# Two streams on one core: another order in which each engine takes their steps

**Profiler page.** How to read it: one execution, slowest core, us unless ns; L and a number is a source line. 1 busy time by engine, 2 the same in 40 slices (tenths; PEclk the granted TensorE clock), 3 DMA queues, 4 the chain that set the end, 5 groups by cost and what they waited for, 6 DMA issues and landing times.

```text
span 1047.6 us, 17726 instructions
## 1 busy us (share of the span) xinstructions
PE 857.2 (82%) x6440; PEld 493.9 (47%) x6440; DVE 761.8 (73%) x1826; ACT 446.8 (43%) x993; POOL 156.5 (15%) x182
## 2 busy tenths in 40 slices
PE   3677678799888889889776898899988688886996
PEld 1233234433556657457335376433355335552575
DVE  7886687786576782595487665776589895998575
ACT  1662763311322206316442512332278863898332
POOL 1362262210000202001242520000000000000000
PEclk8798698998989999899888999999995566657598
DMA  7100000000000000000000000000000000000000
GB/s 223 48 1 1 0 1 0 2 0 1 1 1 1 2 2 3 1 2 3 2 0 2 0 2 3 1 1 0 1 2 1 0 1 1 1 1 1 1 8 8
DMA packets 3000, 8.54 MB, mean 8 GB/s; under 512 B 1593, under 2 KB 1593, under 8 KB 2721
## 3 DMA queue, kind: packets, MB, share of 16 engines
q1 hardware_dynamic: 2914, 7.41, 2.4%
HBM read 7.08 MB, written 0.34 MB: 7 GB/s over the span
## 4 chain that ended last, share of the span: by engine, by line
PE 49%; DVE 25%; ACT 6%; issue 4%; POOL 1%; DVEq 0%; ACTq 0%; POOLq 0%
PE banks L1687 3%; PE banks L2759 3%; PE banks L2778 3%; PE banks L619 3%; DVE ffn_maxima L1911 2%; PE banks L1301 2%; PE banks L1971 2%; PE banks L1186 2%; PE banks L1845 1%; PE banks L2950 1%; DVE attn_low L3214 1%; PE banks L1529 1%; DVE attn_e L3232 1%; DVE attn_e L3241 1%; DVE xn L1120 1%
## 5 line engine op out<-in xcount | busy, mean ns | idle before, releaser
L599 POOL TENSOR_TENSOR sums<-sums,neg_half 82x4 f32<-82x4 f32 x44 | 44.8, 1029 | 543.4 <-DVE sums L556 543.4
L732 POOL TENSOR_TENSOR mamba_drive<-mamba_spread_b,mamba_dtx 128x328 f32<-128x328 f32 x64 | 56.6, 890 | 58.3 <-ACT mamba_spread_b L890 28.9
L1015 DVE TENSOR_TENSOR_SCAN mamba_state<-banks,mamba_drive 128x328 f32<-128x328 f32 x64 | 53.5, 836 | 12.1 <-ACT banks L898 5.9
L797 PE MATMUL banks<-mamba_prod,p_embed 128*128 128x328 f32 x128 | 50.5, 481 | 3.9 <-DVE mamba_y L1006 3.3
L1998 ACT ACTIVATE ffn_probs<-banks 82x984 f32<-82x984 f32 x32 | 30.6, 983 | 45.3 <-PE banks L1860 45.0
L619 PE MATMUL banks<-p_embed 128*32 128x256 f32 x168 | 46.4, 400 | 0.8 <-ACT mamba_hid L921 0.5
L1687 PE MATMUL banks<-low,xT 128*82 128x512 f32 x64 | 36.5, 711 | 10.4 <-issue 10.4
L2817 ACT ACTIVATE ffn2b_act<-banks 128x328 f32<-128x328 f32 (+1 forms) x44 | 19.4, 444 | 53.5 <-PE banks L2759 53.5
L1911 DVE TENSOR_REDUCE ffn_maxima<-banks 82x4 f32<-82x328 f32 x64 | 38.6, 660 | 3.8 <-PE banks L1872 3.3
L3329 ACT ACT_TABLE_LOAD x23 | 29.5, 1283 | 27.4 <-DVE ffn_z L1232 12.4
L890 ACT ACTIVATE mamba_spread_b<-banks 128x328 f32<-128x328 f32 x64 | 28.3, 442 | 30.0 <-PE banks L768 30.0
(11 more groups left out here) (438 smaller groups left out, 2311.9 us busy)
## 6 DMA issues: line engine op xcount, KB each, us to landing
p_rest<-p_rest_dram SPq DMA_DIRECT2D x1, 2476.0 KB
low<-p_low_rest_dram SPq DMA_DIRECT2D x1, 1524.5 KB
patches<-p_patches_dram SPq DMA_DIRECT2D x3, 288.0 KB, 3.8
p_pairs<-p_pairs_dram SPq DMA_DIRECT2D x1, 514.0 KB
p_scan<-p_scan_dram SPq DMA_DIRECT2D x1, 419.5 KB
p_narrow_rest<-p_narrow_rest_dram SPq DMA_DIRECT2D x1, 381.0 KB
h<-p_text_dram SPq DMA_DIRECT2D x2, 164.0 KB
out_dram<-h SPq DMA_DIRECT2D x4, 82.0 KB
```

The costliest lines, as they stand in the source:

```text
L599: pool.tensor_tensor(sums, sums, half, ALU.pow).then_inc(rstd_ready, 1)
L732: pool.tensor_tensor(drive[:, q % 3, :], spread_b[:, q % 3, :], dtx[:, g, :], ALU.mult).then_inc(drive_ready, 1)
L797: pe.matmul(S[:, 0:COLS], w.ident[:, :], prod[:, q % 3, :], start=(q % QG == 0), stop=(q % QG == QG - 1)).then_inc(y_sum, 1)
L1015: dve.tensor_tensor_scan(state[:, q % 3, :], decay_bank(q), drive[:, q % 3, :], 0.0, ALU.mult, ALU.add).then_inc(scanned, 1)
```

**Old kernel.**

- median of 3 runs: 1051.54 us (1049.32 to 1058.79)
- the profiled execution: 1049.35 us, span 1047.6 us
- TensorE products busy: 857.2 us, 82%
- TensorE weight loads busy: 493.9 us, 47%
- VectorE busy: 761.8 us, 73%
- ScalarE busy: 446.8 us, 43%
- GpSimd busy: 156.5 us, 15%
- granted TensorE clock, mean: 0.862 of full
- chain that ended last: TensorE 49%, VectorE 25%, ScalarE 6%, issue 4%, GpSimd 1%

**Reference program.**

```python
h = _L0_tok_ref(x, L0_tok_W, L0_tok_b)            # 8 x 36 x 64, patches of 16x16x3
h = jnp.concatenate([h, txt], axis=1)             # 8 x 164 x 64
h = h + _L0_attn_ref(_layernorm(h), ...)          # Mamba: conv, scan over 164 tokens, 16 states, small MLP
h = h + _L0_ffn_ref(_layernorm(h), ...)           # 8 experts by a gate
h = h + _L1_attn_ref(_layernorm(h), ...)          # causal linear attention, 8 heads
h = h + _L1_ffn_ref(_layernorm(h), ...)           # 4 heads, gated attention experts, small MLP
h = h + _L2_attn_ref(_layernorm(h), ...)          # attention, 8 heads of 64
h = h + _L2_ffn_ref(_layernorm(h), ...)           # rope attention, then top-2 of 8 experts, 170 wide
h = h + _L3_attn_ref(_layernorm(h), ...)          # attention, 8 heads, sin/cos/exp damping of the weights
h = h + _L3_ffn_ref(_layernorm(h), ...)           # top-2 of 8 experts, 128 wide, gelu
return h
```

**Modification.** The four tuples of `TURNS` are replaced; nothing else in the file changes. The new table came from a search over orders that was made for a kernel without the products of `spare`; those products stay here. The tuples have 640 entries together where they had 528. Every engine still takes all the steps of each stream in that stream's own order.

Two places of the new table can be read directly. On TensorE the last entries were 61 steps of stream 1 (its attn3), 27 of stream 0 and 29 of stream 1 (ffn3 of each); now, after 48 steps of stream 1, stream 0 gives 1, stream 1 gives 1, stream 0 gives 2, stream 1 gives 11, and then 1, 1, 8, 1, 6, 1, 8, 3, 1, 24 in turn, so that both head transposes of stream 1's ffn3 stand between stream 0's hidden products. On VectorE the last block of each stream was 41 and 51 steps and is 40 and 51.

```diff
 TURNS = {
     "tensor": (
-        12, 1, 52, 1, 44, 4, 4, 1, 1, 57, 1, 44, 2, 6, 1, 1, 4, 1, 15, 18, 14, 1, 5, 1, 12, 12, 1, 5, 1, 12,
-        13, 1, 1, 1, 44, 1, 1, 14, 1, 2, 1, 1, 1, 2, 1, 3, 1, 3, 1, 8, 1, 3, 1, 4, 1, 17, 2, 2, 1, 7, 6, 2, 1,
-        1, 1, 1, 1, 1, 1, 1, 8, 1, 6, 3, 2, 4, 1, 23, 7, 1, 1, 1, 11, 6, 1, 1, 1, 1, 1, 8, 1, 2, 1, 3, 6, 1, 3,
-        1, 3, 1, 15, 1, 6, 1, 30, 1, 5, 26, 1, 36, 1, 5, 5, 1, 1, 1, 61, 5, 1, 1, 1, 61, 27, 29,),
+        4, 1, 2, 1, 102, 4, 4, 1, 1, 56, 1, 45, 2, 1, 1, 6, 4, 1, 14, 1, 1, 16, 1, 1, 15, 1, 3, 1, 12, 9, 1, 3,
+        1, 16, 1, 1, 6, 1, 5, 1, 37, 1, 3, 1, 5, 1, 2, 12, 1, 2, 1, 2, 1, 3, 1, 1, 1, 3, 1, 7, 1, 2, 1, 7, 1,
+        15, 2, 1, 1, 9, 6, 2, 1, 1, 1, 1, 1, 1, 1, 1, 7, 1, 2, 1, 5, 1, 1, 1, 1, 1, 1, 26, 5, 1, 6, 1, 5, 1, 3,
+        4, 1, 2, 1, 2, 1, 9, 1, 2, 1, 1, 6, 1, 3, 1, 3, 1, 17, 1, 4, 1, 12, 1, 20, 1, 2, 2, 1, 12, 1, 5, 1, 44,
+        1, 2, 1, 1, 4, 1, 1, 1, 47, 1, 13, 5, 2, 48, 1, 1, 2, 11, 1, 1, 8, 1, 6, 1, 8, 3, 1, 24,),
     "scalar": (
-        24, 1, 33, 1, 6, 1, 21, 1, 1, 4, 2, 2, 1, 73, 4, 6, 3, 1, 4, 1, 5, 1, 1, 1, 1, 9, 26, 2, 2, 26, 15, 1,
-        3, 2, 29, 12, 5, 2, 1, 2, 1, 4, 1, 4, 1, 1, 2, 11, 3, 8, 9, 1, 2, 2, 3, 1, 3, 1, 3, 1, 2, 1, 2, 3, 1,
-        2, 1, 14, 1, 3, 1, 10, 2, 2, 1, 1, 8, 2, 1, 1, 4, 7, 3, 1, 1, 1, 3, 2, 1, 1, 14, 1, 1, 20, 2, 2, 2, 1,
-        5, 2, 1, 1, 2, 1, 121, 5, 1, 1, 1, 2, 1, 121, 19, 22,),
+        4, 1, 2, 2, 78, 1, 1, 4, 2, 1, 1, 74, 4, 6, 1, 1, 6, 1, 1, 1, 6, 9, 1, 1, 25, 3, 2, 12, 1, 10, 2, 3, 8,
+        1, 4, 1, 2, 1, 23, 1, 5, 2, 1, 1, 1, 8, 5, 1, 1, 3, 1, 1, 1, 6, 1, 1, 1, 1, 1, 9, 1, 1, 1, 1, 1, 8, 7,
+        1, 2, 1, 2, 1, 2, 1, 2, 1, 5, 1, 1, 1, 1, 1, 2, 2, 2, 2, 1, 1, 1, 27, 4, 1, 1, 1, 5, 1, 1, 1, 1, 2, 1,
+        2, 1, 1, 2, 3, 3, 1, 1, 1, 3, 2, 2, 2, 14, 3, 1, 3, 1, 7, 2, 10, 1, 1, 4, 1, 3, 2, 121, 4, 1, 4, 2,
+        121, 8, 1, 10, 1, 1, 20,),
     "vector": (
-        10, 3, 2, 2, 12, 5, 2, 1, 5, 1, 94, 107, 1, 5, 1, 1, 34, 1, 3, 17, 2, 2, 1, 10, 4, 1, 12, 2, 30, 41, 1,
...
-        1, 6, 1, 1, 1, 1, 187, 3, 2, 3, 1, 1, 1, 1, 3, 2, 5, 41, 51,),
+        9, 2, 1, 1, 1, 2, 1, 6, 2, 1, 111, 106, 1, 7, 32, 1, 5, 11, 2, 3, 1, 3, 5, 1, 2, 7, 5, 4, 4, 1, 1, 1,
...
+        1, 3, 1, 7, 2, 1, 3, 1, 183, 1, 1, 1, 5, 1, 5, 5, 1, 183, 1, 3, 3, 2, 2, 1, 3, 3, 1, 2, 1, 1, 40, 51,),
     "gpsimd": (
-        3, 2, 34, 34, 5, 4, 1, 1, 2, 3, 5, 1, 1, 2, 18, 9, 1, 3, 1, 3, 1, 1, 7, 1, 5, 2, 1, 4, 1, 7, 3, 3, 3,
-        3, 3, 3, 3, 3, 1, 1,),
+        2, 1, 1, 1, 34, 34, 5, 4, 1, 1, 2, 2, 1, 2, 5, 2, 17, 3, 1, 2, 1, 3, 1, 8, 10, 1, 3, 2, 2, 10, 3, 4, 2,
+        3, 3, 1, 2, 3, 2, 1, 1, 2,),
 }
```

**Effect.** Slower: a run takes 1.7% more time than it did.

The kernel with the new table took 1073.01 us (median of 4 runs, 1065.59 to 1076.45), the kernel before 1054.92 us (4 runs, 1049.32 to 1058.79); the ratio is 1.0166, with a 95% interval of 1.0088 to 1.0244. The forecast was 1044 us, between 1027 and 1061.

The account below looks back on a forecast made before the run. No one engine was taken to leave a large hole (TensorE busy 857.2 of 1047.6 us, VectorE 761.8), so gains come from idle time at seams: 2 us plus 6, less 1; 1051.5 less about 7 is 1044 us, between 1027 and 1061.

Parts of the forecast that it names:

- Every term has to come from idle time between instructions.: Whole kernel: no product, activation or transfer is added or taken away, so only idle time between instructions can change.
- The last seam: End of stream 0's last layer: stream 1's token turns and three hidden products move between or ahead; 2 us won.
- The other seams: Heads of layers, first products and last sums elsewhere: waits for normalized and turned tokens shrink; perhaps 6 us won.
- The way to the other side: Steps taken too early block an engine for both streams; ten seams losing 1.5 us each make 1066 us; slower 0.17.
- The filling products: L619's 168 products, absent from the kernel the table was laid out for, get in some steps' way; 1 us lost.

**Why the prediction was wrong.**

**The main cause.** The new order makes TensorE run longer at half clock, and that is most of the loss. On average the kernel before had a span of 1052.0 us with 304 us of it at half clock (40 runs), the new table 1073.2 us with 347 us (10 runs): 21.2 us of span for 43 us of half clock. From run to run of one and the same table each microsecond at half clock goes with 0.36 us of span, and in the stretch of stream 1's attn1 31 us of it cost 13.15 us, 0.42 each; so half clock explains 15 to 18 of the 21 us. That it is the cause, and not only goes along, is shown by acting on it: with 48 more filling products recorded, in the attn1 waits of both streams and ahead of the weighings in ffn2a, the new table had 291 us of half clock on average and took 1058.7 us where it takes 1073 to 1079, with more work on TensorE, and the old table with the same additions had 301 us and took 1061.5. The rest of the loss is waiting in ffn1, told below. The Trainium skill (TensorE: Matmul & The Clock Gate, Terms) puts the penalty at the half clock time times a half; these runs show 0.36 to 0.42. In the stretch of stream 1's attn1 most of that gap is that the products took less than twice as long at half clock (eighteen of them 2.78 us and 1.53): TensorE's busy time grew by 13.7 us and its waits shrank by only 0.6.

**"Every term has to come from idle time between instructions."** This is the step that failed: the forecast said that, since nothing is added or taken away, only idle time can change. TensorE's idle time stayed (190.4 and 188.7 us); the time of the products themselves moved, 857.2 to 883.1 us, though not one was added. The forecast used the granted clock only to say that one stretch was full, and never asked whether the order could change it. Stages that stood at a clock of 1.00 with waits of 2 us in them, such as stream 1's attn1, could only lose.

**The last seam, 2 us won.** The forecast put the second stream's head turns between the first stream's last hidden products, which saves 0.8 us of waiting, and gave 1 us for three hidden products that move ahead. The turns did go up between the first stream's hidden products, and the wait between them is gone from the chain. The chain of the new table then has this in its place:

```profile
1041.50 1.28 ACT L3329
...
1043.38 6.87 PE banks L1301 x24
```

ScalarE's table load (1.28 us) now stands between the first stream's last sum and the second stream's hidden products. Counted from the first stream's third output product, the one that waits for VectorE (1027.70 us, before 1002.24), the second stream's first hidden products start after 9.8 us, before after 12.2. Those behind its gate start after 15.7 us, before after 17.1, since TensorE waits 2.36 us for ScalarE ahead of them. From that output product to the end it is 44.1 us, before 45.4: 1.3 us won, so the size was near, by another way than told. The three hidden products that move up into the other stream's weighing did so at half clock.

**The other seams, 6 us won.** Not seen. The forecast took 6 us, without a sum, from 33 us that TensorE and its loader wait for normalized tokens and 63 us that ScalarE waits for turned ones. The 33 us count the same waits twice: at 22.47 us in the kernel before the loader has waited 9.75 us and the products 9.58 for the same tokens, and so at each turn where the products wait. The loader's 18.9 us is all there was, and half of it, this 9.8 us, comes in the first layer, at the kernel's start, and is no seam. The waits hardly moved for the better; in the new table they are (who for whom, us in total, times, longest):

```profile
ACT xT L643 <- PE banks L612: 56.2, 17, 18.1
...
PEld banks L612 <- DVE xn L561: 19.5, 11, 9.8
...
PE banks L612 <- DVE xn L561: 15.0, 5, 9.6
```

Before, these rows had 63.2, 18.9 and 14.2 us in total. The first fell by 7.0 us, but the forecast itself had it mostly off the chain; the other two grew by 0.6 and 0.8. Outside the three stretches all stages together came to -1.0 us, with 2.8 us won in stream 0's attn3, 3.1 in the last two stages, and 4.0 lost in ffn1.

The loss in ffn1 comes with the order too. From its first product to the first of stream 0's attn2 it took 173.7 us in three profiles of the new order (twice as it is, once with the head turn put back) and 169.7 and 169.4 in two of the old one (as it is, and with that turn moved away), in all five at a clock of 0.96 and with 146.5 to 146.8 us of TensorE products. It stays when the attn1 and ffn2a waits are filled (175.7 and 168.4 us, at 0.94 and 0.97) and without any filling product (179.8 and 175.1 us, at 0.88 and 0.90). So of the 3 to 6 us that the clock leaves, about 4 are longer waits here. They are spread thin: the longest group of them, TensorE waiting for VectorE's maxima (L1911), went from 6.3 to 7.4 us.

**The way to the other side.** It was told as steps taken too early that block an engine, up to 1066 us. The time was beyond that, and the longest wait for normalized tokens stayed 9.8 us. Longer waits there were, about 4 us in ffn1; the larger part of the loss has another mechanism, the clock.

**The filling products, 1 us lost.** They were seen as in the way of some steps, and the 1 us had no sum behind it. Their part is the opposite one: without any of them the old order took 1087 us and the new one 1081, 34 and 28 us more than the kernel before has with them, at 453 and 434 us of half clock. The old order gains those 34 us by them, the new one, at 1073 to 1079 us, only 2 to 8.

**What stays open.** Which part of the new order makes the clock fall in these places. The obvious candidate, the turn that the new table takes out of a 2 us wait, does not explain it alone: put back, the kernel took 1075.7 us and the clock fell at the same place; taken out of the kernel before, it took 1060.3 us, ratio 1.0009 (0.9957 to 1.0061), though in the one profile of that kernel the clock fell in this wait, and in stream 0's as well, which was not touched. In a pair of profiles, with the same products and the same 2.08 us wait to within 0.03 us, one clock fell and the other did not. In two profiles of the new table the falls came at the same work each time. The turns moved at ffn2a were put back on TensorE alone, where they then waited 3.73 us for VectorE, so their part is open. A candidate that no run here tested is when the work comes relative to something that these traces don't show: the work ahead of stream 1's attn1 comes 6 us later in the new table. The Trainium skill (TensorE: Matmul & The Clock Gate, What's actually happening) says that the gate's timing runs free of the kernel's start, so that one kernel can be cold for longer in one run than in another. The scatter of the kernel before, 1046.5 to 1063.9 us over 40 runs, agrees with that, while the repeated places of the new table show that the kernel itself has a part in it.

**What to carry to other kernels.**

Before forecasting a reordering, read the granted clock by stage: a stage at full clock with waits of 2 us ahead of small products can fall to half clock and stay there, as attn1 did here for 31 us, whatever the new order wins at the seams. Compare orders by TensorE's busy time as well as by its idle time; here the busy time of unchanged products moved by 25.9 us, and it was the clock. Putting a step back on one engine is a test only if the engine that feeds it has its old order too. A few filling products in such waits brought the two orders here from about 20 us apart to within 3, at a price for the better one, and an order searched for one set of fillers has to be measured again on another.

**What the runs showed of the hardware.**

- A stage in which TensorE is recorded busy without a gap can stay at half clock: 31.00 us busy of 31 us at 0.50 in the new order's profile (mostly products of 82x82 weights with 65 columns). The clock rose during eight recorded filling products of 128 rows with 256 columns, 3.09 us where they take 1.91 at full clock.
- In attn1 products took less than twice as long at half clock: eighteen of them 2.78 us and 1.53.
- An idle time of 2.08 us at the same place of attn1, with small products around it, was followed by a fall of the clock in four of ten cases; one of 2.48 or 2.49 us in three of three.
- Adding 48 recorded products made the new table faster by 14 to 20 us (1058.7 against 1073.0 and 1078.8).
